# Soft mixture of experts: one pass of logits stored in DRAM and read back, folding in place of strided reductions

### Which function is being tuned?

```
logits = (einsum('tzd,ed->tze', x, phi_w) + phi_b).reshape(t, z, n, p)   # 8, 512, 64, 32
D = softmax(logits, axis=3)      # over the 32 slots of one expert
C = softmax(logits, axis=2)      # over the 64 experts, for one slot
X_tilde = clip(einsum('tznp,tzd->npd', D, x), -33000, 65000)
X_tilde = tanh((X_tilde - mu) * rsqrt(var + LN_EPS))
Y_tilde = einsum('npd,ndH->npH', X_tilde, expert_w) + expert_b[:, None, :]
Y = einsum('tznp,npH->tzH', C, Y_tilde)
```

### What does the change do?

The dispatch part becomes one run of 128 tiles over both slot halves, unrolled in the program, in 16 rounds of one batch and half. Layer norms are made once and kept for all batches. ScalarE copies each tile of logits from PSUM to SBUF (LR); VectorE reads it there, and a DMA stores it in DRAM. The bias row is prepared in 16 partitions and spread by DMA, and constants are set by GpSimd. The combine part makes no logits and no layer norm: it loads each 128 x 2048 tile of logits, takes maxima and sums by folding the tile in halves (1024, 512, 256, 128, 64, then 32 elements) with tensor_tensor, and keeps two buffers of weights. All its work is put in one line of 32 tiles. The expert part only gets a buffer for its normalised slots.

```diff
+        stored = nc.dram_tensor("l1f_logits", [B * T, P, SL], F32, kind="Internal").ap()
...
+            def parts_of(n):
+
+
+                rnd, k = n // TILES, n % TILES
+                return rnd, rnd % B, k, k // 2, rnd // B * 2 + k % 2
...
+                sp.wait_ge(s_set, 3)
+                sp.wait_ge(s_parts, 3)
+                for k, row in enumerate((0, 32, 64)):
+                    sp.dma_start(biasb[row:row + 1, :].rearrange("o (r n) -> o r n", r=BR), part[:, k, :]).then_inc(s_bias, 16)
+                for n in range(N):
+                    _, b, _, t, q = parts_of(n)
+                    sp.wait_ge(s_lr, n + 1)
+                    sp.dma_start(stored[b * T + t, :, q * QW:(q + 1) * QW], LR[:, n % ROWS, :]).then_inc(s_st[n % ROWS], 16)
+                for i in range(ROWS):
+                    sp.wait_ge(s_st[i], 16 * (N // ROWS))
...
+            def _(pool):
+                nc.gpsimd.memset(zeros[:, :], 0.0).then_inc(s_set, 1)
+                nc.gpsimd.memset(onesb[:, :], 1.0).then_inc(s_set, 1)
+                nc.gpsimd.memset(biasb[:, :], 0.0).then_inc(s_set, 1)
+                for n in range(N):
+                    pool.wait_ge(s_sum, n + 1)
+                    if n >= RING:
+                        pool.wait_ge(s_use, n - RING + 1)
+                    nc.gpsimd.tensor_tensor(in_slots(DW[:, n % RING, :]), in_slots(LC[:, n % RING, :]),
+                                            r[:, n % RING, :].unsqueeze(2).to_broadcast([P, NG, NP]),
+                                            ALU.mult).then_inc(s_dw, 1)
...
+                def shift(n):
+                    rows = in_slots(LR[:, n % ROWS, :])
+                    dve.wait_ge(s_lr, n + 1)
+                    ch.link(nc.vector.tensor_reduce(m[:, n % 2, :], rows, AX.X, ALU.max))
+                    if n >= RING:
+                        dve.wait_ge(s_dw, n - RING + 1)
+                    nc.vector.tensor_tensor(in_slots(LC[:, n % RING, :]), rows,
+                                            m[:, n % 2, :].unsqueeze(2).to_broadcast([P, NG, NP]),
+                                            ALU.subtract).then_inc(s_sub, 1)
+
+                def total(n):
+                    dve.wait_ge(s_exp, n + 1)
+                    ch.link(nc.vector.tensor_reduce(r[:, n % RING, :], in_slots(LC[:, n % RING, :]), AX.X, ALU.add))
+                    nc.vector.reciprocal(r[:, n % RING, :], r[:, n % RING, :]).then_inc(s_sum, 1)
...
+                for n in range(N):
+                    rnd, _, k, _, _ = parts_of(n)
+                    if k == 0:
+                        pieces = pieces_of(rnd + 1) if rnd + 1 < B else []
+                        if rnd == B:
+                            half_out(0)
+                    for c in turns_at(n):
+                        turned(rnd + 1, c)
+                    if n + LEAD < N:
+                        shift(n + LEAD)
+                    if n + LEAD <= N:
+                        total(n + LEAD - 1)
+                    for piece in pieces[2 * k:2 * k + 2]:
+                        piece()
+                    if pieces and k == 2:
+                        dve.sem_inc(s_xn, 1)
+                half_out(1)
...
+                def rows(n):
+                    act.wait_ge(s_lg, n + 1)
+                    if n >= ROWS:
+                        act.wait_ge(s_sub, n - ROWS + 1)
+                        act.wait_ge(s_st[n % ROWS], 16 * (n // ROWS))
+                    nc.scalar.copy(LR[:, n % ROWS, :], lbanks[n % 3][:, :]).then_inc(s_lr, 1)
...
+                for n in range(N):
+                    if n == B * TILES + LEAD:
+                        half_out(0)
+                    rows(n)
+                    if n:
+                        exps(n - 1)
+                exps(N - 1)
+                half_out(1)
...
+                for n in range(LEAD):
+                    logits(n)
+                for n in range(N):
+                    rnd, b, k, t, q = parts_of(n)
+                    for c in turns_at(n):
+                        turn(rnd + 1, c)
+                    if n + LEAD < N:
+                        logits(n + LEAD)
+                    if n == B * TILES:
+                        pe.wait_ge(s_out, 4)
+                        clear()
+                    pe.wait_ge(s_dw, n + 1)
+                    for j in range(4):
+                        i = q % 2 * 4 + j
+                        last = pe.matmul(acc[:, i // 2, (i % 2) * D:(i % 2) * D + D], DW[:, n % RING, j * P:(j + 1) * P],
+                                         XN[:, b, t, :], start=False, stop=False, skip_group_check=True)
+                    last.then_inc(s_use, 1)
+                    if (n + 1) % (B * TILES) == 0:
+                        pe.matmul(acc[:, 3, :], zeros[:, 0:P], zeros[:, :], start=False, stop=True,
+                                  skip_group_check=True).then_inc(s_acc, 1)
...
+                for n in range(N):
+                    if n >= LOADS:
+                        sp.wait_ge(s_sub, 2 * (n - LOADS + 1))
+                    sp.dma_start(LG[:, n % LOADS, :], stored[n, :, :]).then_inc(s_ld[n % LOADS], 16)
...
+                def fold(dst, rows, op):
+
+
+                    width = SL // 2
+                    ch.link(nc.vector.tensor_tensor(tree[:, :], rows[:, 0:width], rows[:, width:SL], op))
+                    while width > 2 * NP:
+                        width //= 2
+                        ch.link(nc.vector.tensor_tensor(tree[:, 0:width], tree[:, 0:width], tree[:, width:2 * width], op))
+                    ch.link(nc.vector.tensor_tensor(dst, tree[:, 0:NP], tree[:, NP:2 * NP], op))
+
+                def weights(n):
+                    dve.wait_ge(s_ld[n % LOADS], 16 * (n // LOADS + 1))
+                    fold(m[:, n % 2, :], LG[:, n % LOADS, :], ALU.max)
+                    if n >= 2:
+                        dve.wait_ge(s_cw, n - 1)
+                    for half in range(2):
+                        nc.vector.tensor_tensor(LC[:, n % 2, half_of(half)].rearrange("p (n q) -> p n q", q=NP),
+                                                LG[:, n % LOADS, half_of(half)].rearrange("p (n q) -> p n q", q=NP),
+                                                m[:, n % 2, :].unsqueeze(1).to_broadcast([P, NE // 2, NP]),
                                                 ALU.subtract).then_inc(s_sub, 1)
 
-                def total(n, t, ch):
-                    dve.wait_ge(s_exp, n * 2 + 2)
-                    dve.wait_ge(s_cw, n + 1)
-                    ch.link(nc.vector.tensor_reduce(r[:, :], by_slot(LC[:, t % 2, :]), AX.X, ALU.add))
-                    nc.vector.reciprocal(r[:, :], r[:, :]).then_inc(s_rec, 1)
-
-                for c in range(DC):
-                    turned(ch0, None, c)
-                weights(0, 0, ch0)
-                total(0, 0, ch0)
-                per = LN_STEPS + T * (QB4 + 2) + 2 * DC
-                for b in range(0, B):
-                    ch = Chain(dve, s_v, per, b, ch0.n)
-                    pieces = layer_norm_pieces(nc, ch, lambda t: g.X[:, bass.ds(b * ROW + (ROW + t * D), D)],
-                                               lambda t: XN[:, t, :], st)
-                    for t in range(1, T + 1):
-                        weights(b * T + t, t, ch)
-                        if t == T - 1:
-                            for c in range(DC):
-                                turned(ch, b, c)
-                        total(b * T + t, t, ch)
-                        for piece in pieces[3 * t - 3:3 * t]:
-                            piece()
-                        if t == 2:
-                            dve.sem_inc(s_xn, 1)
-                        row = g.X[:, bass.ds(b * ROW + (t - 1) * D, D)]
-                        at = D_AT["out", t - 1]
-                        dve.wait_ge(s_df, fills(b) + (at + 1))
-                        nc.vector.scalar_tensor_tensor(row, dbanks[at % 2][:, 0:D], g.tg[:, 5:6], row,
-                                                       ALU.mult, ALU.add).then_inc(s_de, 1)
-                    ch.done()
+                def total(n):
+                    dve.wait_ge(s_exp, 2 * n + 2)
+                    fold(r[:, n % 2, :], LC[:, n % 2, :], ALU.add)
+                    nc.vector.reciprocal(r[:, n % 2, :], r[:, n % 2, :]).then_inc(s_rec, 1)
+
+                def taken(n):
+                    row = g.X[:, n * D:(n + 1) * D]
+                    dve.wait_ge(s_of, n + 1)
+                    nc.vector.scalar_tensor_tensor(row, outs[n % 2][:, :], g.tg[:, 5:6], row, ALU.mult, ALU.add).then_inc(s_oe, 1)
...
+                for n in range(N + 3):
+                    if n < N:
+                        weights(n)
+                    if 0 < n <= N:
+                        total(n - 1)
+                    if n >= 3:
+                        taken(n - 3)
...
+                    if n >= 2:
+                        pool.wait_ge(s_tf, (n - 1) * QB4)
+                    nc.gpsimd.tensor_tensor(CW[:, n % 2, :].rearrange("p (n q) -> p n q", q=NP),
```

(6 more changed lines are left out.)

### What does the profiler show before the change?

How to read it: one execution, slowest core, us unless ns; L and a number is a source line. 1 busy time by engine, 2 the same in 40 slices (tenths; PEclk the granted TensorE clock), 3 DMA queues, 4 the chain that set the end, 5 groups by cost and what they waited for, 6 DMA issues and landing times. The chain is left out here.

```text
span 6388.4 us, 70513 instructions
## 1 busy us (share of the span) xinstructions
PE 5446.6 (85%) x25520; PEld 3249.6 (51%) x25520; DVE 4201.2 (66%) x7564; ACT 2481.5 (39%) x4246; POOL 1350.3 (21%) x799
## 2 busy tenths in 40 slices
PE   5888888888788868886888779999699969999798
PEld 2433334433444436664677534343388843333687
DVE  5666666554666668786777755555476766666787
ACT  3455544542555531111122134445444425545222
POOL 1443344440333322221222300000000022222000
PEclk8999999999999989897999879999899979999899
DMA  1000000000000000003000042323100023332000
GB/s 50 4 4 4 4 4 4 1 5 5 20 7 7 4 14 1 1 1 119 1 1 1 20 73 40 70 47 60 45 1 1 1 47 73 73 70 37 26 1 27
DMA packets 121232, 155.02 MB, mean 24 GB/s; under 512 B 18739, under 2 KB 75509, under 8 KB 120629
## 3 DMA queue, kind: packets, MB, share of 16 engines
q1 hardware_dynamic: 120886, 150.51, 10.7%
HBM read 112.72 MB, written 37.75 MB: 24 GB/s over the span
## 5 line engine op out<-in xcount | busy, mean ns | idle before, releaser
L416 POOL TENSOR_TENSOR l0x_SU<-l0x_SU,l0x_PT 128x1024 f32<-128x1024 f32 x192 | 462.7, 2410 | 340.7 <-ACT l0x_PT L632 339.6
L1423 DVE TENSOR_REDUCE l2x_negm<-l2x_d 128x2 bf16<-128x1024 f32 x256 | 315.0, 1231 | 251.0 <-PE l2x_d L1178 244.3
L1423 DVE TENSOR_REDUCE l3x_negm<-l3x_d 128x2 bf16<-128x1024 f32 x256 | 311.5, 1228 | 156.1 <-PE l3x_d L1175 152.1
L632 ACT ACTIVATE l0x_PT<-l0x_a 128x512 f32<-128x512 f32 x512 | 279.8, 595 | 343.4 <-PE l0x_a L522 340.5
L799 DVE TENSOR_REDUCE l0x_mpart<-l0x_d 128x2 f32<-128x1024 f32 x256 | 305.8, 1217 | 144.9 <-PE l0x_d L492 140.9
L1291 ACT ACTIVATE l2x_PT<-l2x_a 128x512 f32<-128x512 f32 x512 | 278.0, 595 | 299.9 <-PE l2x_a L1206 299.2
L1291 ACT ACTIVATE l3x_PT<-l3x_a 128x512 f32<-128x512 f32 x512 | 278.0, 595 | 225.1 <-PE l3x_a L1206 225.0
L2650 PE MATMUL l1c_d<-l1f_XS,l1c_CT 128*128 128x256 f32 x1024 | 258.3, 403 | 59.1 <-DVEq L2157 40.6
L533 PE MATMUL l0x_o<-l0x_PT,l0x_V 128*64 128x512 f32 x1024 | 298.6, 663 | 8.3 <-ACT l0x_OS L638 8.3
L521 PE MATMUL l0x_a<-l0x_QA,l0x_KHI 128*128 128x512 f32 x512 | 243.3, 475 | 63.8 <-ACT l0x_PT L632 63.8
L2296 ACT ACTIVATE l1a_LC<-l1a_LC 128x512 f32<-128x512 f32 x134 | 84.6, 632 | 519.2 <-DVEq L2239 519.2
(11 more groups left out here) (561 smaller groups left out, 14073.7 us busy)
## 6 DMA issues: line engine op xcount, KB each, us to landing
l1b_EW<-in_L_expert_w SPq DMA_DIRECT2D x16, 1024.0 KB, 9.3
l2x_scr<-l2x_KN SPq DMA_DIRECT2D x16, 1024.0 KB, 4.3
l3x_scr<-l3x_KN SPq DMA_DIRECT2D x16, 1024.0 KB, 4.3
l2x_KD<-l2x_scr SPq DMA_DIRECT2D x96, 128.0 KB, 6.6
l2x_QD<-l2x_scr SPq DMA_DIRECT2D x96, 128.0 KB, 9.3
l3x_KD<-l3x_scr SPq DMA_DIRECT2D x96, 128.0 KB, 5.8
l3x_QD<-l3x_scr SPq DMA_DIRECT2D x96, 128.0 KB, 8.7
X<-in_x SPq DMA_DIRECT2D x1, 4096.0 KB, 14.2
```

The lines of the kernel that those rows point to most:

```text
L416: nc.gpsimd.tensor_tensor(total, so_far, PT[:, i % NPAIR, :, :], ALU.add).then_inc(s_su, 1)
L632: nc.scalar.activation(PT[:, i % NPAIR, e, :], A.slot(fill)[:, :], ACT.Exp).then_inc(A.emptied, 1)
L1423: nc.vector.tensor_reduce(dst[:, 2 * h:2 * h + 2, 0], out[:, :, :], AX.X, ALU.max, negate=True)\
```

### How fast was the old version?

| | |
|---|---|
| median of 3 runs | 6410.35 us (6405.32 to 6424.17) |
| profiled execution | 6390.22 us, span 6388.4 us, mean granted TensorE clock 0.936 |
| TensorE busy | 5446.6 us (85%) |
| VectorE busy | 4201.2 us (66%) |
| ScalarE busy | 2481.5 us (39%) |
| GpSimd busy | 1350.3 us (21%) |
| DMA | 155.02 MB, 24 GB/s over the span |

### What was predicted before the run?

The prediction took TensorE to bound dispatch and VectorE, in series with GpSimd's product, to bound combine. Savings of about 80 us in dispatch and some 125 plus 40 in combine, about 245 together, gave 6,165 us, range 6,060 to 6,245.

### Faster or slower?

The kernel now needs 4.3% less time.

The changed kernel takes 6138.24 us (median of 4 runs, 6127.79 to 6144.29) against 6417.26 us for the kernel before in the same comparison: a ratio of 0.9567, 95% interval 0.9545 to 0.959. That is 279 us between the medians. The profiled execution has a span of 6139.7 us against 6388.4, so 248.7 us less; the profiled execution of the kernel before (6390.22 us) lies 27 us under the median of this comparison, so the traces show less of the gain than the medians.

The account below looks back on a forecast made before the run.

Parts of the forecast that it names:

- the time: Whole kernel: 6,165 us, range 6,060 to 6,245, about 245 us saved; chances 0.95 faster, 0.02 same, 0.03 slower.
- VectorE becomes the limit of combine, and GpSimd's product stands in line with it: Combine: without logits VectorE limits; its 9.6 us and GpSimd's 4.6 us product exclude one another, counted serially.
- sizes in combine: Combine, per tile: fold 3.2 us, VectorE 9.6, GpSimd's product 4.6, TensorE 10.2.
- The serial tile: Combine: VectorE's work and GpSimd's product one after the other, 14.2 us a tile, 454 us in all.
- A further 40 us: Combine: extra saving beyond some 125 us, in case part of the exclusion is hidden and at the part's start.
- TensorE's remaining work: Combine: without logits TensorE keeps 326 us, 10.2 us a tile.
- TensorE sets the pace of dispatch, 4.0 us a tile: Dispatch: TensorE's work stays, 128 tiles take 512 us, saving 48, about 80 with the hole and the start.
- TensorE's floor: Dispatch: TensorE busy 3.8 us a tile, against 4.3 us of time, in the kernel before.
- the way to the other side: GpSimd's exclusion and the ScalarE hop stretch dispatch to 5.5 us a tile, combine stays at 18: about 6,520; slower 0.03.

### Why was the prediction right?

**The main cause.** Work that was done two or three times is now done once, and this has two separate effects. In dispatch layer norms are made once and kept for all batches, so its second half runs without them: by the two traces that part is 87 us shorter, 63 of them in this half. Storing the logits has no share in this, as dispatch makes each of them once in both kernels. In combine the stored logits spare TensorE a second making, and with it go a further making of the norms and the turning of rows to columns: 172 us shorter.

With the new dispatch and the old combine the kernel took 6315.8 us, 90 us below the 6405.8 of the kernel before; with both parts new 6138.2 us. Of the 178 us between these two, logits made again on TensorE beside the new combine gave back 69 us (6207.4 us). Leaving the layer norms out of the old combine brought 40 us (6276.0 us). The trace of that run shows 5.5 us a batch for turning rows, about 44 us over 8 batches, which the new combine also lacks; this share is read from the trace and was not taken away by itself. The rest, some 25 us, was not tried apart. The traces show two pieces of it: the old combine, even without those norms, has its first product of weights 29.5 us behind the last matmul of the expert part, against 20.7 us in the new one with logits made again, and it makes a 33rd tile of logits that no output uses, 6.65 us of TensorE's time by what the other tiles take. All these differences are of medians taken in several comparisons, in which the kernel before itself took 6402 to 6417 us; the traces bear out the larger ones (87 and 172 us by parts).

**Step: the time.** Predicted were 6,165 us in a range of 6,060 to 6,245; measured 6138.24 us. The split was close too: 80 us expected of dispatch and 165 of combine, against 87 and 172 by the traces. In part this was luck: in dispatch and in combine errors cancelled, as the steps below show.

**Step: VectorE becomes the limit of combine, and GpSimd's product stands in line with it.** Right. A tile of 128 tokens takes 13.58 us, 9.07 in which VectorE works and 4.5 of GpSimd's product, one after the other. A fold takes the maxima or sums of a tile by halving it with two-source operations; its first step, 1.22 us alone, took 5.45 us beside the product and ended 1.08 us after it. Strided reductions, which have one source, ran beside the product at 3.71 us; with them in place of the folds a tile took 11.13 us and the kernel 6065.7 us, 73 us less. So the folding was no cause of the gain: it cost 73 us of what the other changes gave. The Trainium skill, in "SBUF — State Buffer", section "Who interferes with whom" and the part on SBUF's two sides, says that VectorE and GpSimd hold a common pair of ports exclusively for a whole instruction, and that a VectorE operation with two SBUF inputs needs it against a GpSimd operation that reads SBUF. This case's traces agree: 5.45 us against 1.22. The Trainium skill, in "VectorE: DVE Perf Modes", section "Rules for kernel authors", advises thinking of restructuring a tensor_reduce on a hot path. Here the measurement goes the other way, 73 us in favour of the reduction, since both sources of the fold's steps lie in SBUF.

**Step: sizes in combine.** The serial tile was put at 14.2 us and is 13.58. VectorE's part was put at 9.6 us and is 9.07 outside the product: its steps of one tile last 9.4 us, with the fold itself at 3.2 us as estimated (1.22 + 1.73 + 0.19 us and gaps), and some 0.4 of that lies beside the product. A further 40 us had been added in case part of the exclusion stays hidden, and for the start of the part. Next to nothing stays hidden, those 0.4 us a tile; the shorter tile and the shorter start made up for that, which is luck. TensorE's remaining work was read off its busy sum as 10.2 us a tile; with logits made again it kept up at 15.70 us, of which 6.65 are logits, so it is 9.05 us. Busy records of neighbouring matmuls overlap (0.39 us long, 0.23 us apart), so a sum over groups of them is an upper bound.

**Step: TensorE sets the pace of dispatch, 4.0 us a tile.** This missed, and that the mean came right is luck: 501 us for 128 tiles is 3.9, but no half ran at that. The first half runs at 286 us for 64 tiles, 4.5 each, paced by VectorE's layer norms, for which TensorE stands idle 47.9 us before turning rows. The second half, without norms, runs at 215 us, 3.4 each, below the 3.8 us that the busy time had given as TensorE's floor, taken at a granted clock of 0.91 against 1.00 in this half. Leaving the later norms out of the first half too brought it to 219 us and the kernel to 6077.0 us. So most of the 87 us of dispatch is the second half, which took 278 us before and takes 215 without norms, 63 us. The hole between the halves gives 17 us (20 before, 3 after) and the start 10 (36 and 26); the first half gives nothing, it is 6 us longer. ScalarE's copy of the logits to SBUF and the 128 stores cost nothing that shows: the second half has TensorE busy for 213 of 215 us with both in place.

**Step: the way to the other side.** A slower kernel had been thought possible if dispatch was stretched to 5.5 us a tile while combine tiles stayed at 18 us. Neither came about: the slower half of dispatch had 4.5, and a combine tile 13.58.

### What carries over to other kernels?

When a result is needed twice, storing it can free more than the engine that made it: ask what else the second making dragged along (here norms and the turning of rows, for which TensorE waited). Before a reduction is replaced by a tree of two-source operations in SBUF, look at what GpSimd does meanwhile; a longer one-source reduction that runs beside it can be the better one. Take an engine's floor from the distance of its starts in a full stretch, not from a sum of busy records, and do it half by half when the halves do different work.

### What did the runs show of the hardware?

The granted TensorE clock was 0.89 in the first half of dispatch, where TensorE waited for each batch's norms, and 1.00 in the second; with the norms left out it was 1.00 in both. After one such wait, of 6.74 us, the granted clock was 0.55 over 6.6 us, with matmuls of logits 0.43 us apart, and then 1.00 again, with 0.23 us: near the two levels of 1.2 and 2.4 GHz. So the waits cost TensorE twice: 47.9 us of idle time, and 19 us in which the same work was slower (busy 236.7 us against 217.5 without the norms), together the 67 us by which the half was shorter without them.

A strided tensor_reduce of 128 x 2048 elements in SBUF, stride 32, took 3.7 us, the same beside a GpSimd product as alone (3.71 and 3.75). Stores of 33.5 MB during dispatch (128 of 256 KB, 2.4 us each to landing) and their loads in combine (32 of 1 MB, 4.8 us each) ran beside everything else: the second half of dispatch had TensorE busy for 213 of 215 us, and in combine VectorE stood waiting for a load only once, 5.2 us before the first tile.
